# An adaLN block with routed experts: groups of rows share expert tiles in pairs, and three small reorderings

## What was changed

Groups 1 to 6 form the pairs (1, 2), (3, 4), (5, 6), each with 2 x 8 + 7 = 23 tiles in common; group 0 stays alone with 15. VectorE finds the slots of a group at the end of its period, for the second of a pair behind those of the first (more steps), and the experts of the tiles only behind the second. GpSimd scatters each group in the period after it, as before. PLAN changes: 8 and 7 tiles in periods 2 and 3, then 12 and 11 in turn, one tile in slot 2, and 23 sparse tiles and 8 dense ones behind the loop (before: 15 in each of the periods 2 to 7, then 15 and 8). ScalarE makes xn a tile at a time between the relus of slot 1, and puts h2, h1 and the shares between those of slot 3; VectorE's `shift` goes ahead of v. The gathers and the sums at the end (FINALS, by period and slot; FINALS_BEHIND, by tile) move too: the last sum, of group 6, stands behind the last dense tile (91), where it was behind the third last (110 of 0 to 112).

```diff
-CHUNKS = ((0,), (1,), (2,), (3,), (4,), (5,), (6,))
+CHUNKS = ((0,), (1, 2), (3, 4), (5, 6))
...
+TILE_STEPS = {g: sum(9 if o != CHUNKS[CHUNK_OF[o]][0] else 4 for o in range(g)) for g in CHUNK_OF}
+PASSED = [sum(3 if len(groups) == 2 else 1 for groups in CHUNKS[:c]) for c in range(len(CHUNKS))]
...
-PLAN = ((0, 0, 0, 0), (0, 0, 0, 0), *((4, 4, 4, 3),) * 6)
+PLAN = ((0, 0, 0, 0), (0, 0, 0, 0), (0, 3, 1, 4), (0, 3, 1, 3), (4, 3, 1, 4), (4, 3, 1, 3), (4, 3, 1, 4), (4, 3, 1, 3))
...
-STAGED_EARLY = (1, 2, 3, 4, 5, 6)
-
-GATHERS = ((), (), (), (0,), (1,), (2,), (3,), (4,), (5, 6))
-FINALS = {(4, 0): 0, (5, 0): 1, (6, 0): 2, (7, 0): 3}
-FINALS_BEHIND = {97: 4, 105: 5, 110: 6}
-
-BIAS_T, BIAS_MM = 96, 99
+STAGED_EARLY = (1, 2, 3)
+
+GATHERS = ((), (), (), (), (0,), (), (1,), (2,), (3, 4, 5, 6))
+FINALS = {(5, 0): 0, (7, 0): 1}
+FINALS_BEHIND = {62: 2, 76: 3, 85: 4, 89: 5, 91: 6}
+
+LEARNT = {1: 0, 3: 1, 5: 2, 7: 3}
+
+BIAS_T, BIAS_MM = 64, 67
...
-            def scatter(c, first, last):
-
-                todo = [(g, j, k) for g in CHUNKS[c] for j in range(J) for k in range(K)][first:last]
-                for g, j, k in todo:
-                    if (j, k) == (0, 0) or (g, j, k) == todo[0]:
-                        pool.wait_ge(h2_done, g + 1)
-                        pool.wait_ge(slot_done, sum(len(groups) for groups in CHUNKS[:c + 1]))
-                        pool.wait_ge(cleared[c % 2], 16)
-                        if c >= 2:
-                            for q, quad in enumerate(QUADS):
-                                if quad.chunk == c - 2:
-                                    pool.wait_ge(x_loaded[q % RING], 16 * (q // RING + 1))
+            def scatter(g, first, last):
+
+                c = CHUNK_OF[g]
+                pool.wait_ge(h2_done, g + 1)
+                pool.wait_ge(slot_done, g + 1)
+                pool.wait_ge(cleared[c % 2], 16)
+                if c >= 2:
+                    for q, quad in enumerate(QUADS):
+                        if quad.chunk == c - 2:
+                            pool.wait_ge(x_loaded[q % RING], 16 * (q // RING + 1))
+                for j, k in [(j, k) for j in range(J) for k in range(K)][first:last]:
                     nc.gpsimd.indirect_dma_start(
                         h_slots[c % 2], bass.IndirectOffsetOnAxis(ap=slot[:, g, j, k:k + 1], axis=0),
                         h2[:, g % 4, j, :], None).then_inc(scattered[c], 16)
...
-                ended = [c for c, groups in enumerate(CHUNKS) if groups[-1] == p - 1]
-                for c in ended:
-                    scatter(c, 0, J)
+                if p:
+                    scatter(p - 1, 0, J)
                 rstd_of_x2(p)
-                for c in ended:
-                    scatter(c, J, J + K)
+                if p:
+                    scatter(p - 1, J, J + K)
                 if p + 2 < G:
                     rstd_of_in(p + 2)
-                for c in ended:
-                    scatter(c, J + K, None)
+                if p:
+                    scatter(p - 1, J + K, K * J)
                 for g in GATHERS[p]:
...
+            def normalise_x2(g, tiles):
                 act.wait_ge(shift_done, g + 1)
-                for j in range(J):
+                for j in tiles:
...
+            def beside(period, slot_no, i):
+
+                if slot_no == 1 and i < J:
+                    normalise_x2(period, range(i, i + 1))
+                if slot_no == 3 and i == 0 and period != DENSE:
+                    h2_of(period)
+                if slot_no == 3 and i < BG and period + 2 < G:
+                    h1_of(period + 2, range(i, i + 1))
+                if slot_no == 3 and i == BG:
+                    shares_of(period)
...
-                for u in units_of(period, slot_no):
+                for i, u in enumerate(units_of(period, slot_no)):
                     if not (UNITS[u].tile == 0 and period < G and slot_no == 0):
                         for q in prefetched(u):
                             take_rows(q)
                     relu_of(u)
+                    if period < G:
+                        beside(period, slot_no, i)
...
-                normalise_x2(p)
                 h2T_of(p)
                 ffn(p, 2)
-                if p != DENSE:
-                    h2_of(p)
-                if p + 2 < G:
-                    h1_of(p + 2)
-                shares_of(p)
                 ffn(p, 3)
             ffn(G, 0)
+            store_final(FINALS_BEHIND[len(UNITS) - 1])
...
-            def slots_of(c):
-
-                groups, n = CHUNKS[c], J * len(CHUNKS[c])
-                dve.wait_ge(count_mm, groups[-1] + 1)
+            def slots_of(g):
+
+
+                c, half = CHUNK_OF[g], g % 2
+                second, n = g != CHUNKS[c][0], J * (CHUNKS[c].index(g) + 1)
+                dve.wait_ge(count_mm, g + 1)
                 total = bank_e[:, E * J:E * J + E]
+                ranks = bank_e[:, 0:E * J].rearrange("p (e j) -> p e j", e=E)
                 nc.vector.tensor_tensor(over[:, :, 0:n], total.unsqueeze(2).to_broadcast([P, E, n]),
                                         full_tiles[:, 0:n].unsqueeze(1).to_broadcast([P, E, n]), ALU.is_gt).then_inc(tiles_step, 1)
-                dve.wait_ge(tiles_step, 4 * c + 1)
-                nc.vector.tensor_reduce(tiles_e[:], over[:, :, 0:n], AX.X, ALU.add).then_inc(tiles_step, 1)
-                dve.wait_ge(tiles_step, 4 * c + 2)
-                nc.vector.tensor_tensor_scan(ends_e[:], ones_e[:], tiles_e[:], 0.0, ALU.mult, ALU.add).then_inc(tiles_step, 1)
-                dve.wait_ge(tiles_step, 4 * c + 3)
-                nc.vector.tensor_tensor(starts_e[:], ends_e[:], tiles_e[:], ALU.subtract).then_inc(tiles_step, 1)
-                dve.wait_ge(tiles_step, 4 * c + 4)
-                for g in groups:
-                    last = g == groups[-1]
-                    counted = bank_e[:, 0:E * J].rearrange("p (e j) -> p e j", e=E) if last else count[:, g % 2]
-                    nc.vector.scalar_tensor_tensor(out=spot[:], in0=starts_e[:].unsqueeze(2).to_broadcast([P, E, J]),
-                                                   scalar=float(P), in1=counted, op0=ALU.mult, op1=ALU.add).then_inc(spot_done, 1)
-                    dve.wait_ge(spot_done, g + 1)
-                    nc.vector.tensor_tensor(spot_k[:], onehot[:, g % 2],
-                                            spot[:].rearrange("p e j -> p j e").unsqueeze(2).to_broadcast([P, J, K, E]),
-                                            ALU.mult).then_inc(spot_k_done, 1)
-                    dve.wait_ge(spot_k_done, g + 1)
-                    with nc.allow_low_precision(reason="slot numbers are small integers"):
-                        nc.vector.tensor_reduce(slot[:, g], spot_k[:], AX.X, ALU.add).then_inc(slot_done, 1)
-                nc.vector.tensor_tensor(passed[:, 0:TILES[c], :], tile_no[:, 0:TILES[c]].unsqueeze(2).to_broadcast([1, TILES[c], E - 1]),
-                                        ends_e[0:1, 0:E - 1].unsqueeze(1).to_broadcast([1, TILES[c], E - 1]),
+                dve.wait_ge(tiles_step, TILE_STEPS[g] + 1)
+                nc.vector.tensor_reduce(tiles_e[:, second, :], over[:, :, 0:n], AX.X, ALU.add).then_inc(tiles_step, 1)
+                dve.wait_ge(tiles_step, TILE_STEPS[g] + 2)
+                if not second:
+                    nc.vector.tensor_tensor_scan(ends_e[:, 0, :], ones_e[:], tiles_e[:, 0, :], 0.0, ALU.mult, ALU.add).then_inc(tiles_step, 1)
+                    dve.wait_ge(tiles_step, TILE_STEPS[g] + 3)
+                    nc.vector.tensor_tensor(starts_e[:, 0, :], ends_e[:, 0, :], tiles_e[:, 0, :], ALU.subtract).then_inc(tiles_step, 1)
+                    dve.wait_ge(tiles_step, TILE_STEPS[g] + 4)
+                    firsts = starts_e[:, 0, :].unsqueeze(2).to_broadcast([P, E, J])
+                else:
+                    nc.vector.tensor_tensor(added_e[:], tiles_e[:, 1, :], tiles_e[:, 0, :], ALU.subtract).then_inc(tiles_step, 1)
+                    nc.vector.scalar_tensor_tensor(out=past[:], in0=tiles_e[:, 0, :].unsqueeze(2).to_broadcast([P, E, J]),
+                                                   scalar=float(P), in1=ranks, op0=ALU.mult, op1=ALU.is_le).then_inc(tiles_step, 1)
+                    dve.wait_ge(tiles_step, TILE_STEPS[g] + 4)
+                    nc.vector.tensor_tensor_scan(ends_e[:, 1, :], ones_e[:], added_e[:], ends_e[:, 0, E - 1:E],
+                                                 ALU.mult, ALU.add).then_inc(tiles_step, 1)
+                    dve.wait_ge(tiles_step, TILE_STEPS[g] + 5)
+                    nc.vector.tensor_tensor(starts_e[:, 1, :], ends_e[:, 1, :], added_e[:], ALU.subtract).then_inc(tiles_step, 1)
+                    dve.wait_ge(tiles_step, TILE_STEPS[g] + 6)
+                    nc.vector.tensor_tensor(jump_e[:], starts_e[:, 1, :], ends_e[:, 0, :], ALU.subtract).then_inc(tiles_step, 1)
+                    dve.wait_ge(tiles_step, TILE_STEPS[g] + 7)
```

(104 more changed lines are left out.)

## The computation

```python
h = _layernorm(x) * (1 + ca) + sa                    # per sequence, from c and wmod
q, k = relu(h @ W_q.T + b_q), relu(h @ W_k.T + b_k)
v, A = h @ W_v.T + b_v, sigmoid(h @ W_a.T + b_a)
wk = k * exp(reverse_cumsum(log(A + 1e-06)))         # along the sequence
scores = where(tril, q @ wk.T, 0.0)
x = x + ga * (scores @ v) / (scores.sum(-1) + 1e-6)
h = _layernorm(x) * (1 + cb) + sb
w, idx = top_k(h @ Wg.T + bg, 2); w = softmax(w)
y_e = relu(h @ W1[e].T + b1[e]) @ W2[e].T + b2[e]    # for the two chosen of 8 experts
out = x + gb * (w[0] * y_idx0 + w[1] * y_idx1)
```

## The kernel as it stood

| | before |
|---|---|
| time, median of 3 | 284.9 us (284.51 to 285.05) |
| the profiled execution | 281.77 us, its span 280.0 us |
| TensorE matmuls busy | 240.3 us (86%), 1689 |
| VectorE / ScalarE / GpSimd busy | 156.2 / 147.0 / 132.4 us |
| mean granted clock of TensorE | 0.976 of 2.4 GHz |
| moved by DMA | 53.99 MB, 61067 packets |

### Its profile

One profiled execution on the slowest core, in us unless ns is written; L12 is line 12 of the kernel. 1 busy time (PEld: TensorE's weight loads), 2 busy tenths in 40 slices (PEclk: granted clock), 3 DMA queues, 4 the chain that ended last, 5 costly groups with the idle time before them and its releaser, 6 DMA issues.

```text
span 280.0 us, 5428 instructions
## 1 busy us (share of the span) xinstructions
PE 240.3 (86%) x1689; PEld 204.3 (73%) x1689; DVE 156.2 (56%) x657; ACT 147.0 (53%) x397; POOL 132.4 (47%) x150
## 2 busy tenths in 40 slices
PE   5878797869989998997899789997797789999982
PEld 5455686758887887786878687887686689867762
DVE  2685878784439534965486737643660303453364
ACT  2213442445765575566556664774377347563530
POOL 6100218554404576557645773775477407217200
PEclk9599999999999999999999999999999959999999
DMA  6599914198298429944994399459746953323011
GB/s 180 192 280 349 352 34 153 40 307 282 73 332 261 152 79 284 348 149 119 325 307 148 85 314 335 162 166 325 255 154 208 327 190 84 105 75 81 24 39 37
DMA packets 61067, 53.99 MB, mean 193 GB/s; under 512 B 5080, under 2 KB 56944, under 8 KB 61040
## 3 DMA queue, kind: packets, MB, share of 16 engines
q1 hardware_dynamic: 52640, 43.72, 48.0%
q0 software_dynamic: 3584, 7.35, 9.0%
q10 hardware_dynamic: 4816, 2.58, 3.5%
HBM read 18.12 MB, written 14.76 MB: 117 GB/s over the span
## 4 chain that ended last, share of the span: by engine, by line
PE 57%; DVE 17%; ACT 12%; issue 5%; DMA 3%; POOL 3%; SPq 1%; ACTq 0%; DVEq 0%; POOLq 0%
PE y L954 20%; PE hidden L954 17%; PE bank_b L954 6%; PE bank_e L954 4%; ACT relu L554 3%; ACT h2T L489 3%; ACT xn L511 3%; PE bank_a L954 2%; PE bank_c L1079 2%; DVE yq L795 2%; PE bank_d L1019 2%; POOL h_slots L440 1%; DMA xg<-h_slots 1%; PE bank_d L954 1%; DVE part L813 1%
## 5 line engine op out<-in xcount | busy, mean ns | idle before, releaser
L954 PE MATMUL y<-wall,relu 128*128 (+1 forms) x508 | 79.6, 286 | 12.6 <-ACT relu L554 11.2
L954 PEld LDWEIGHTS y<-wall,relu 128*128 128x128 f32 x508 | 66.3, 192 | 24.9 <-ACT relu L554 16.1
L554 ACT ACTIVATE relu<-hidden,wst 128x128 f32<-128x128 f32 x210 | 65.3, 369 | 36.0 <-PE hidden L954 35.8
L440 POOL DMA_INDIRECT h_slots<-h,slot x56 | 58.5, 1045 | 53.1 <-issue 53.1
L452 POOL DMA_INDIRECT yg<-y_slots,slot x56 | 53.5, 955 | 36.9 <-issue 16.5
L954 PE MATMUL hidden<-xgT,wst 128*128 128x128 f32 x420 | 64.5, 279 | 0.9 <-issue 0.9
L954 PEld LDWEIGHTS hidden<-xgT,wst 128*128 128x128 f32 x420 | 56.0, 195 | 1.6 <-issue 1.5
L795 DVE TENSOR_TENSOR yq<-y,wst 128x512 f32<-128x512 f32 (+1 forms) x26 | 16.9, 651 | 61.6 <-PE y L954 61.6
L426 POOL TENSOR_TENSOR rstd<-var_eps,half_power 128x4 f32<-128x4 f32 x8 | 8.3, 1040 | 23.1 <-DVE var_eps L627 23.1
L511 ACT ACTIVATE xn<-x_all,shift,rstd 128x128 f32<-128x128 f32 x32 | 13.1, 483 | 8.6 <-DVE shift L695 6.1
L561 ACT ACTIVATE relu<-hidden,column_data 128x512 f32<-128x512 f32 x16 | 10.9, 686 | 12.4 <-PE hidden L954 12.4
(11 more groups left out here) (145 smaller groups left out, 371.0 us busy)
## 6 DMA issues: line engine op xcount, KB each, us to landing
wst<-wall SPq DMA_DIRECT2D x105, 193.0 KB
xg<-h_slots SPq DMA_DIRECT2D x21, 256.0 KB, 3.5
y_slots<-yq SPq DMA_DIRECT2D x21, 256.0 KB
x_all<-x_dram SPq DMA_DIRECT2D x8, 256.0 KB, 6.9
h_slots<-zeros SPq DMA_DIRECT2D x2, 1024.0 KB, 9.2
rows<-gate_rows SPq DMA_DIRECT2D x8, 256.0 KB, 7.3
out_dram<-x_all ACTq DMA_DIRECT2D x7, 256.0 KB, 2.3
xg<-h_slots SPq DMA_DIRECT2D x7, 192.0 KB, 4.1
```

Source lines behind the costliest of these rows:

```text
L440: nc.gpsimd.indirect_dma_start(h_slots[c % 2], bass.IndirectOffsetOnAxis(ap=slot[:, g, j, k:k + 1], axis=0), h2[:, g % 4, j, :], None).the ...
L554: last = nc.scalar.activation(relu[:, u % 2, hb, 0:P], ps[:, hb * P:(hb + 1) * P], ACT.Relu, bias=staged[:, hb:hb + 1])
L954: return nc.tensor.matmul(dst, lhsT, rhs, start=start, stop=stop)
```

## Timing with the edit

The kernel now needs 4.5% less time.

The kernel after takes 272.3 us (271.19 to 272.58), the one before 284.8 us in the same comparison: ratio 0.955, interval 0.953 to 0.958, 12.5 us less. The forecast was 261 us, between 254 and 267.

The account below looks back on a forecast made before the run. It took an almost full TensorE as the bound where the change acts; -23 - 5 - 4 - 2 + 3 + 3.6 + 1.5 + 2 was given as -24 us, predicting 261 us, between 254 and 267.

Parts of the forecast that it names:

- the count of the tiles: Whole kernel: padded tiles fall from 105 to 84, so 21 x 4 of the 420 recorded hidden matmuls go.
- the 9 us put for the three reorderings: Loop: xn between relus, shift ahead of v, saves some 5 us of TensorE's waits; h2 and h1 between relus some 4.
- 23 us for the tiles: Net tile saving: 28.6 us less up to the transposition of xn in period 7, 5.5 us more behind it.
- a wait in period 2: Period 2 need not stand still for its first rows: 2 us less, an estimate.
- 3 + 3.6 + 1.5 + 2 us: Added costs: waits ahead of the logits, slots of second groups, last sum behind the last dense tile, gathers holding ScalarE.
- The price of a tile, 1.1 us: TensorE, almost full from period 2 on: each tile removed, with its share of a row transposition, saves an estimated 1.1 us.
- 5.5 us for five more tiles: Behind the transposition of xn in period 7, ahead of the dense tiles: 27 tiles where 22 ran, 5.5 us more.
- 2 us for gathers that hold ScalarE: At the end: gathers, 8 a group and each about 1 us busy, may hold ScalarE for 2 us more.
- the forecast's rival: Late rows or experts every period, clock falling in idle gaps, gathers stretching the tail: 287 us; slower given 0.04.
- Waits for the slots of a second group: Second group of each pair: about five more small VectorE steps before its slots are known, 1.2 us three times.
- those ahead of the logits, for h2T: With one tile ahead of the logits TensorE waits some 0.5 us a period, 3 us more in all.
- the last sum behind the last dense tile: Kernel end: the sum of group 6 lands behind the last dense tile, 1.5 us more.

## Review

### Why the prediction was wrong

**The direction and the count of the tiles were right.** The forecast took 21 of 105 padded tiles away; 84 of 420 recorded hidden matmuls are gone, and the time fell from 284.8 to 272.3 us. It foresaw 24 us less, and 12.5 us came.

**The step that failed is the 9 us put for the three reorderings on top of the pairs.** The forecast of 24 us has two parts. The pairs should bring 15 us: 23 us for the tiles and 2 us for a wait in period 2, against 3 + 3.6 + 1.5 + 2 us that they cost. xn, h2 and h1 between the relus, with shift ahead of v, should bring 5 + 4 us more, read from waits in a trace with 15 tiles a period. Measured, the pairs without the reorderings took 271.6 us, about 12 us less than before (ratio 0.958, interval 0.948 to 0.968, so 9 to 15 us); both together 12.5 us less (0.955). On top of the pairs the reorderings are worth nothing that the runs can tell from zero, and this is the main cause of the outcome: some 8 of the 11 to 12 us that are missing stand here, some 3 us, hardly clear of the noise, at the pairs. On the old kernel the reorderings alone gave 277.9 us, 6.2 us less (0.978, interval 0.971 to 0.985). The two savings were added as if they were independent, and they are not.

**What took the place of the saving is a wait at the relus.** With the reorderings a relu stands behind an xn that waits for shift: in period 3 ScalarE stood for 3.45 us and TensorE for 3.68 us. The stretch from the xn of period 2 to that of period 3 took 25.6 us so, 22.0 us with the pairs alone, and 22.1 us with only the xn of period 3 put back behind the relus. Over the kernel TensorE's waits for xn fell from 8.4 us (pairs alone) to 4.3 us, and those for relus rose from 8.7 to 13.4 us. But with the xn of period 3 put back the kernel still took 272.3 us, with longer stretches at lower clocks beside the shorter one, so what this one stop costs the whole stays open.

**The price of a tile, 1.1 us, held in half of the loop.** In the changed kernel three of the six stretches between the xn of one period and the next lost 13 tiles and 15.6 us, 1.2 us a tile. The other three lost 13 tiles as well and only 5.9 us. These are the three in which VectorE finds the slots of the second group of a pair, in more steps; TensorE waited 3.5 us for slots in them. In the one with the stop in period 3 VectorE needs 8.8 us from the slots to shift, almost without a pause; in the other two GpSimd also does eight gathers and four scatters ahead of an rstd. No run takes these causes apart. The old kernel with three tiles left out of each group, 21 in all, and without pairs took 273.1 us, 9.7 us less or 0.46 us a tile; up to the xn of period 7 fifteen tiles gave 4.1 us, behind it six gave 6.5 us. There, too, GpSimd did eight gathers and four scatters, 1.28 us from one to the next, before an rstd whose input had been there for 5.1 us, and TensorE stood for 3.56 us; but the clock was also low, 0.922, and no run tells the two apart. The figure does not carry over to the changed kernel as it is, which gathers only three groups in the loop where the old one gathers five.

**The end of the loop was under-priced, by less.** In the two profiled executions (280.0 and 270.3 us) the way up to the xn of period 7 became 21.4 us shorter, where the terms of the forecast give 33.0 us; behind it 11.7 us were added, where they give 9.0 us. For the stretch from there to the first dense tile the forecast had 5.5 us for five more tiles and 2 us for gathers that hold ScalarE; it grew by 10.4 us, from 32.7 to 43.1 us. With the sum of group 3 four tiles later and the stores of two sums two tiles later the stretch took 37.1 us and the kernel 266.8 us, 3.6 to 5.5 us less. The gather came late because SyncE stored the last y of the pair (3, 4) only at 204.4 us, between loads of later quads, so that eight gathers could start only at 210.0 us.

**The clock was in the forecast's rival, not in its sum.** The mean granted clock fell from 0.976 to 0.944; the missing share grows from 0.024 x 280.0 = 6.7 us to 0.056 x 270.3 = 15.1 us. The falls to 1.2 GHz followed stops of TensorE, of 3.68 us in period 3, of 2.04 us in period 7 and of 1.32 and 1.63 us behind the loop. The Trainium skill says in "TensorE: Matmul & The Clock Gate", in its part on the HAM clock gate, that the default state is throttled and that activity releases the throttle; the trace agrees, since the stretch with the stop of period 3 ran at 1.00 in place of 0.93 once idle transpositions filled its gaps. What that is worth is open: the stretch became 1.0 us shorter, and the kernel's 271.0 us can't be told from 272.3. Executions of one kernel differ in clock, too: with the gaps filled 271.9 us at 0.962 and 268.1 us at 0.985, but the changed kernel 272.3 us at 0.944 and 271.2 us at 0.973. An estimate from these for the fall from 0.976 to 0.944 is anything from 1 to 5 us, so the clock may hold a part of what is missing.

**The smaller terms held, within 1 us.** Waits for the slots of a second group were put at 3.6 us and measured 3.5 us; those ahead of the logits, for h2T, were put at 3 us more and grew from 0.5 to 4.4 us; the last sum behind the last dense tile was put at 1.5 us, and the stretch from the first dense tile to the end grew by 1.3 us, from 34.8 to 36.1 us.

### What to carry to other kernels

Before pricing work taken off the busiest engine, lay the chains of the other engines in the same period side by side with it: what they need between their fixed points is the floor, and only the distance to it can be won. When one change takes away the work that hides a wait, a second change that acts on this wait is worth something else than it was; price the second in the trace that the first would leave. Where a queue runs in program order, look at what stands ahead of a short but urgent instruction (rstd behind gathers, a relu behind xn, a store behind loads).

### What the runs showed of the hardware

GpSimd's indirect transfers of 128 rows kept it busy for 0.96 us (gathers) and 1.05 us (scatters) each in the kernel before, and with twelve tiles a group twelve of them followed each other every 1.28 us, with nothing else on GpSimd meanwhile; eight, a group's scatter or gather, are 10 us of it. The Trainium skill says in "DMA: Bandwidth & Descriptors", in its section on SWDGE and HWDGE, that for transfers issued from GpSimd a Q7 core runs software that computes the descriptors; the trace agrees in that each transfer held GpSimd for about 1 us, and an rstd with its input ready waited 5.1 us behind the last four of the twelve.

Stops of about 2 us were followed by half clock in one place and not in another: in the changed kernel the wait of 2.0 us for the slots in period 7 was (the four matmuls of the next tile took 1.06 us, where 0.61 us is usual), while the one of 2.0 us for xn in period 1 left its stretch at 1.00. The place of such falls moved from kernel to kernel, also to stretches that no edit had touched, and this limits how finely these runs can be compared.
